# A decoder stack on one core: the order of the routing loop, the layout of its one-hots, an earlier transpose of the experts' rows, and mixture weights split inside their first tile

## The chip, the cores and the metric

The kernel runs on one core of one Trainium2 chip. TensorE (PE) multiplies, VectorE (DVE), ScalarE (ACT) and GpSimd (POOL) do the elementwise work, and SyncE (SP) issues most transfers. The metric is the device time of the whole kernel in microseconds (us); lower is better. Names of engines are those of the profile.

## What is computed

Six residual sublayers run over `x` of 64 x 128 tokens with 256 channels, each on the layernorm of `x`. Two matter here, the feed-forward sublayers, both mixtures of experts:

```python
x = x + attn0(layernorm(x)); x = x + xattn0(layernorm(x), ctx)
# L0 ffn: expert choice, E = 8 experts, F = 1024, each takes k = 8192 / 8 = 1024 tokens
route_prob = softmax(xf @ Ws + bs, axis=-1).T
route_vals, routes = top_k(route_prob, k)
h = gelu(einsum('ekd,edf->ekf', xf[routes], W1) + b1[:, None, :])
out = (einsum('ekf,efd->ekd', h, W2) + b2[:, None, :]) * route_vals[..., None]
final = zeros((N, D)).at[routes.reshape(-1)].add(out.reshape(-1, D))
x = x + final; x = x + linear_attn1(layernorm(x)); x = x + xattn1(ctx, layernorm(x))
# L1 ffn: token choice, E = 16 experts and a shared one, H = 128, K = 8 per token
scores = sigmoid(l2norm(xf) @ l2norm(gate_w).T)
y = einsum('neh,ehd->ned', silu(xf @ w_gate[e]) * (xf @ w_up[e]), w_down[e])
x = x + einsum('ned,ne->nd', y, combine) + silu(xf @ sw_gate) * (xf @ sw_up) @ sw_down
```

## The kernel before

The sublayers are phases that follow one another, with a barrier between them. By the trace they run: attention 0 to 1230 us, cross attention to 1873, **routing** (`route_phase`, L1340) 1877 to 2223, **experts** (`expert_phase`, L1737) to 2660, linear attention to 2955, cross attention to 3472, the load of the token-choice weights to 3518, and the **token-choice mixture** (`moe_phase`, L2017) to the end. In each phase every engine has its own program. The programs are made from one list of steps (`unit` or `tile` for one tile, `pre`, `first`, `body`, `last` for the whole), which `run_units` (L79) gives to each engine; an engine emits only its own part of a step and waits on semaphores for the others. So the list sets the order on each engine, and where a step stands in it decides what queues behind its waits.

**Exact products.** Where f32 precision is wanted, an operand is split in two: a high part (rounded to a format that PE multiplies fast, fp32r in the rows) and a low part, operand minus high. A product is then three matmuls.

**Routing, first part** (steps from L1390). 16 units of 4 batches (512 tokens). `LN1` and `LN2` are the layernorm: DVE's statistics (L1511, L1514, L1518), POOL's reciprocal root (L1442), DVE's normalisation `xn` (L1526) and POOL's store of it (L1448). `T` is PE's 8 transposes of `xn` (L1467), copied out of PSUM by ACT in two halves (L1490, `xnT`). `L` is PE's logits (L1476), 8 matmuls of 8 columns, and DVE's addition of the bias (L1532). A unit's steps are LN1(t+1), LN2(t), T(t), L(t-1), on every engine. The records count a logits matmul in f32 as two, so 8 read as 16.

**Routing, second part** (L1586 to L1733). Softmax over 8 experts gives `prob`, [128 partitions, 64 batches, 8 experts] or 512 values a partition. A search of 30 steps finds each expert's threshold, prefix sums rank the chosen tokens, and a token's rank is cut into `hi` and `lo1` (L1696 to L1701). Tokens are then moved to their slots by a product with one-hots. `hot_hi` (L1710) is the one-hot of `hi`, 8 wide, so 64 x 8 x 8 = 4096 values a partition. `rhs` (L1713, L1714, L1716) is `hot_hi` times five factors: the partition's number, the batch's number (`seqno`) and the three bf16 parts of `prob`, `pparts`, which DVE makes at L1705 and L1707. `hot_lo` (L1720) is the one-hot of `lo1`, made for one batch at a time: 8 experts x 128. For each of 64 batches PE multiplies the 8 experts' `hot_lo` by their part of `rhs`, 40 columns each (`dispatch`, L1626), into one PSUM bank, with two buffers of `hot_lo`.

**Experts.** Each of 8 experts has two tiles of 512 tokens; a tile is 4 rounds k. A round has `H` twice (PE L1904: 6 matmuls each; ACT's gelu L1946; DVE's high and low parts L1973, L1976), then `Y` of the tile before (PE L1916: 24 matmuls; DVE L1985, L1988; POOL's scatter L1871). In round 2 comes `GT`, the transposes of the next tile's gathered rows (PE L1890, ACT's high part L1940, DVE's low part `xgT_low` L1968). In round 1 of an expert's second tile comes `SPW`, the split of the next expert's two weights of 128 x 2048: DVE's casts (L1963) and POOL's subtractions (L1859).

**Token-choice mixture.** `load_moe_weights` calls `load_split` (L141): SP loads all 17 experts' weights in five parts (L156), DVE casts each (L166), POOL subtracts (L173), and the phase ends with a barrier. Then `moe_phase` runs 16 tiles of 512 tokens, each over 17 experts: `GU` (PE L2208, gate and up, 12 matmuls; ACT's silu L2252; DVE's product L2341; ACT's and DVE's split of it L2254, L2343), and `DN` of the expert before (PE L2219, DVE's accumulation L2356). The ten steps `AHEAD` prepare the next tile between the experts: layernorm (LN1, LNV, LN2), the gate's norm (LN3: ACT L2239, POOL `moe_norm` L2153), transposes and their split (XT, XS), the router (RT, RTS, RTK, RTC). Tile 0's ten steps stand alone in `pre`.

## Time and profile before

| | us |
|---|---|
| median of 3 runs | 4792.45 (4790.08 to 4792.87) |
| the profiled execution's own time | 4789.17 |
| its span in the trace | 4787.5 |
| PE busy | 4268.2 (89%) |
| DVE busy | 3217.4 (67%) |
| ACT busy | 2168.5 (45%) |
| POOL busy | 1521.9 (32%) |

The span is the trace of one execution; its own time is 1.7 us longer. Times in rows are from the span's start. The granted clock is a share of TensorE's full rate: 1.00 is 2.4 GHz and 0.50 is 1.2 GHz. A row's "x8" means eight instructions drawn together, with the duration from the first start to the last end, and the bracket gives the engine's idle time before it and what ended that.

### The profile page before, as it was taken

The numbers are of one execution on the slowest core, as the hardware profiler recorded it, in microseconds if no ns is written. First come the engines' busy times: TensorE is split into PE (matmuls) and PEld (weight loads), VectorE is DVE, ScalarE is ACT, GpSimd is POOL, SyncE is SP. The second block draws the span as 40 slices with busy tenths as digits, with TensorE's granted clock in tenths as the row PEclk, the third lists the DMA queues.
The fourth block names the chain that finished last, engine by engine and source line by source line (L and its number), as shares of the span: only waits on it lengthen the run. The fifth ranks groups of instructions, "written<-read, shape, count | busy, mean of one in ns | idle before, by whom it ended". The sixth has DMA issues, their size and how long they took to land. (4 is left out here: it accounts for less than half of the span.)

```text
span 4787.5 us, 113351 instructions
## 1 busy us (share of the span) xinstructions
PE 4268.2 (89%) x39304; PEld 3763.5 (79%) x39304; DVE 3217.4 (67%) x11544; ACT 2168.5 (45%) x5400; POOL 1521.9 (32%) x1492
## 2 busy tenths in 40 slices
PE   5999999999799997527899787999959999999999
PEld 4999999999688886525888676888848888888887
DVE  4555555555577775377777586999857777777776
ACT  2656656556577774101222243888713323323232
POOL 2222222222455554102555354888730000000000
PEclk9999999999999998556999898999979999999999
DMA  2000000000122122201332211222220000000000
GB/s 74 25 23 20 23 23 20 25 21 16 58 64 65 59 59 78 96 0 56 80 89 56 56 67 60 75 79 79 68 71 18 10 19 10 19 10 19 10 14 10
DMA packets 185563, 206.11 MB, mean 43 GB/s; under 512 B 17648, under 2 KB 171648, under 8 KB 185216
## 3 DMA queue, kind: packets, MB, share of 16 engines
q1 hardware_dynamic: 165856, 160.84, 11.1%
q0 software_dynamic: 19456, 41.96, 3.5%
q8 instruction: 154, 2.52, 0.2%
q14 instruction: 97, 0.79, 0.1%
HBM read 144.01 MB, written 58.72 MB: 42 GB/s over the span
## 5 line engine op out<-in xcount | busy, mean ns | idle before, releaser
L407 POOL TENSOR_TENSOR xattn_prob<-xattn_prob,xattn_nmax 128x512 f32<-128x512 f32 x512 | 529.6, 1051 | 314.4 <-DVE xattn_nmax L587 314.4
L587 DVE CUSTOM_DVE_ANT_0 xattn_prob<-xattn_s,xattn_maskadd 128x128 f32<-128x128 f32 x2048 | 453.3, 283 | 21.4 <-PE xattn_s L464 10.2
L874 ACT ACTIVATE attn_prob<-attn_prob,attn_nmax 128x128 f32<-128x128 f32 x1024 | 397.1, 397 | 17.8 <-DVE attn_nmax L914 17.8
L2254 ACT ACTIVATE moe_hT<-moe_h 128x512 fp32r<-128x512 f32 x272 | 172.0, 632 | 502.9 <-DVE moe_h L2341 502.9
L2356 DVE SCALAR_TENSOR_TENSOR moe_acc<-moe_d,moe_comb,moe_acc 128x256 f32<-128x256 f32 x960 | 396.7, 475 | 0.0
L548 ACT ACTIVATE xattn_probT<-xattn_t 128x512 f32<-128x512 f32 x512 | 306.4, 598 | 188.0 <-PE xattn_t L472 183.1
L772 POOL TENSOR_TENSOR attn_prob<-attn_prob,attn_rinv 128x512 f32<-128x512 f32 x256 | 260.0, 1042 | 402.2 <-DVE attn_rinv L920 402.2
L2219 PE MATMUL moe_d<-wdown_high,moe_hT 128*128 128x256 f32 x1088 | 311.9, 287 | 33.6 <-DVE moe_acc L2356 33.2
L538 ACT ACTIVATE xattn_prob<-xattn_prob 128x512 f32<-128x512 f32 x512 | 322.3, 630 | 26.1 <-POOL xattn_prob L407 26.1
L472 PE MATMUL xattn_t<-ident,xattn_prob 128*128 128x128 f32 x2048 | 324.6, 281 | 4.9 <-ACT xattn_probT L548 4.5
L2343 DVE TENSOR_TENSOR moe_hT_lo<-moe_h,moe_hT 128x512 fp32r<-128x512 f32 x272 | 188.3, 692 | 190.0 <-ACT moe_hT L2254 190.0
L2219 PE MATMUL moe_d<-wdown_low,moe_hT 128*128 128x256 f32 x1088 | 303.8, 279 | 0.0
L2219 PE MATMUL moe_d<-wdown_high,moe_hT_lo 128*128 128x256 f32 x1088 | 303.7, 279 | 0.0
L842 PE MATMUL attn_m<-attn_xnT_high,wqkv_high 128*128 128x256 f32 x1024 | 299.8, 293 | 2.9 <-DVE attn_xnT_low L954 2.1
L464 PE MATMUL xattn_s<-xattn_kT,xattn_qT 64*128 64x128 f32 x4096 | 298.7, 286 | 3.1 <-ACT xattn_qT L559 1.2
L2159 POOL DMA_DIRECT2D out<-moe_acc x16 | 12.7, 791 | 905.9 <-DVE moe_acc L2360 905.9
L2252 ACT ACTIVATE moe_sg<-moe_g 128x512 f32<-128x512 f32 x272 | 162.8, 599 | 299.9 <-PE moe_g L2208 299.9
L842 PE MATMUL attn_m<-attn_xnT_low,wqkv_high 128*128 128x256 f32 x1024 | 290.9, 284 | 0.0
L842 PE MATMUL attn_m<-attn_xnT_high,wqkv_low 128*128 128x256 f32 x1024 | 290.8, 284 | 0.0
L464 PEld LDWEIGHTS xattn_s<-xattn_kT,xattn_qT 64*128 64x128 f32 x4096 | 249.9, 188 | 47.0 <-issue 28.8
L2341 DVE TENSOR_TENSOR moe_h<-moe_u,moe_sg 128x512 f32<-128x512 f32 x272 | 187.4, 689 | 143.7 <-PE moe_u L2208 97.4
L885 ACT ACTIVATE attn_probT<-attn_t 128x512 f32<-128x512 f32 x256 | 152.8, 597 | 286.1 <-PE attn_t L814 286.1
(351 smaller groups left out, 13429.8 us busy)
## 6 DMA issues: line engine op xcount, KB each, us to landing
xattn_cs<-ctx SPq DMA_DIRECT2D x64, 256.0 KB, 3.1
x_after_xattn<-xattn_xout SPq DMA_DIRECT2D x128, 128.0 KB, 2.1
expert_w_full<-L_ffn_W SPq DMA_DIRECT2D x16, 1024.0 KB, 6.6
attn_xs<-x SPq DMA_DIRECT2D x32, 256.0 KB, 2.7
attn_xres<-x SPq DMA_DIRECT2D x64, 128.0 KB, 2.1
x_after_attn<-attn_xout SPq DMA_DIRECT2D x64, 128.0 KB, 1.7
xattn_xs<-x_after_attn SPq DMA_DIRECT2D x32, 256.0 KB, 3.1
xattn_maskraw<-mask_Bx1xSxS_ik SPq DMA_DIRECT2D x64, 128.0 KB, 2.5
```

Of the source, the lines that this page charges most:

```text
L407: nc.gpsimd.tensor_tensor(prob[g][:, hs, :], prob[g][:, hs, :], nmax[g][:, hs].unsqueeze(2).to_broadcast([P, 4, P]), ALU.subtract).then_in ...
L464: mm = nc.tensor.matmul(s_ps[g % 2][j][:, P * kk:P * kk + P], qT[u][rows, kk, g % 2, cols], kT[u][rows, g % 2, cols], start=True, stop=True)
L472: mm = nc.tensor.transpose(t_ps[:, P * i:P * i + P], prob[g][:, head, :], ident)
L538: nc.scalar.activation(prob[g][:, hs, :], prob[g][:, hs, :], ACT.Exp, scale=-1.0).then_inc(s_exp, 1)
L548: nc.scalar.activation(probT[g % 2][h][:, :, :].rearrange("p h q -> p (h q)"), t_ps[:, :], ACT.Copy).then_inc(s_ptc, 1)
L587: nc.vector.tensor_tensor_reduce(out=prob[g][:, head, :], in0=s_ps[g % 2][head // 4][:, P * (head % 4):P * (head % 4) + P], in1=maskadd[u] ...
L772: nc.gpsimd.tensor_tensor(prob[g][:, hs, :], prob[g][:, hs, :], rinv[g][:, hs].unsqueeze(2).to_broadcast([P, 4, P]), ALU.mult).then_inc(s_ ...
L842: mm = nc.tensor.matmul(t[:, D * c2:D * c2 + D], wt[:, c, P * ch:P * ch + P].bitcast(F32R), x[:, c, :].bitcast(F32R), start=(n == 0), stop ...
L874: nc.scalar.activation(prob[g][:, head, :], prob[g][:, head, :], ACT.Exp, scale=-1.0, bias=nmax[g][:, head:head + 1], accum_out=rsum[g][:, ...
L2219: mm = nc.tensor.matmul(dps[b // 2][:, D * (b % 2):D * (b % 2) + D], h[j][:, P * b:P * b + P].bitcast(F32R), w[:, e, :].bitcast(F32R), sta ...
L2343: nc.vector.tensor_tensor(hT_lo[j][:, :].bitcast(F32R), h_whole[j][:, :], hT[j][:, :], ALU.subtract).then_inc(s_h, 1)
L2356: ins = nc.vector.scalar_tensor_tensor(acc[u][:, b, :], dps[b // 2][:, D * (b % 2):D * (b % 2) + D], comb[u][:, b, e:e + 1], base[:, b, :] ...
```

## The change

Four edits that do not depend on one another.

**1. Routing's logits ahead of the transposes.** PE's program alone puts L(t-1) in front of T(t); all other engines keep their order.

**2. One-hots with the experts innermost.** `hot_hi`, `rhs`, `hot_lo`, `hi` and `lo1` get the 8 experts as their last axis. POOL first writes three constants out over the experts (`iota1_e`, `iotahi_e`, `seqno_e`), and makes `pparts` after `prob`, which DVE did; DVE waits for both (`s_wide`, `s_parts`). PE now reads an expert's columns with a step of 8 elements, which is 16 bytes.

**3. `GT` stands in round 0** of a tile, not in round 2, on all engines.

**4. `load_moe_weights` and its barrier are gone.** A step `SPW(e)` in `moe_phase` loads one expert's three weights of 128 x 256 (SP, into a ring of 4 raw tiles), copies their high parts (ACT) and subtracts (POOL). SPW(0) stands behind LNV and SPW(1) behind LN3 in `pre`, SPW(e+2) behind GU(e) in tile 0. PE waits in tile 0 for an expert's low parts before its GU.

```diff
-        def unit(t, nxt, there):
+        def unit(t, nxt, there, early):
             u = t % 2
+            logits = [("L", 1 - u)] if there else []
             s = [("LN1", (t + 1) % NX)] if nxt else []
-            return s + [("LN2", u, t % NX), ("T", u)] + ([("L", 1 - u)] if there else [])
+            return s + (logits if early else []) + [("LN2", u, t % NX), ("T", u)] + ([] if early else logits)
...
-                run_units(pe, emit, kinds, pre, first, body, turns, last, [])
+                run_units(pe, emit, kinds, *program(True))
...
+            @block.gpsimd
+            def _(pool):
+                nc.gpsimd.tensor_copy(iota1_e[:, :, :], iota1[:, :].unsqueeze(2).to_broadcast([P, P, E])).then_inc(s_wide, 1)
...
+                pool.wait_ge(s_prob, 1)
+                left, n_part = prob, 0
+                for n in range(3):
+                    nc.gpsimd.tensor_copy(pparts[n][:, :, :], left[:, :, :]).then_inc(s_parts, 1)
...
+                        nc.gpsimd.tensor_tensor(prest[n][:, :, :], left[:, :, :], pparts[n][:, :, :], ALU.subtract).then_inc(s_parts, 1)
...
                     for e in range(E):
-                        mm = nc.tensor.matmul(lps[0][:, W * e:W * e + W], hot_lo[u][:, e, :],
-                                              rhs[:, bass.ds(b, 1), e, :, :].rearrange("p a n h -> p (a n h)"),
+                        mm = nc.tensor.matmul(lps[0][:, W * e:W * e + W], hot_lo[u][:, :, e],
+                                              rhs[:, bass.ds(b, 1), :, :, e].rearrange("p a n h -> p (a n h)"),
...
-                nc.vector.tensor_copy(hi[:, :, :], hi_i[:, :, :])
+                nc.vector.tensor_copy(hi[:, :, :].rearrange("p b e -> p e b"), hi_i[:, :, :])
...
+                over = lambda t: t.unsqueeze(2).to_broadcast([P, NB, HI, E])
+                dve.wait_ge(s_wide, 3)
+                seq(nc.vector.tensor_tensor(hot_hi[:, :, :, :], iotahi_e[:, :, :].unsqueeze(1).to_broadcast([P, NB, HI, E]), over(hi[:, :, :]), ALU.is_equal))
...
+                dve.wait_ge(s_parts, 5)
...
-                    nc.vector.tensor_tensor(hot_lo[u][:, :, :], iota1[:, :].unsqueeze(1).to_broadcast([P, E, P]),
-                                            lo1[:, :, bass.ds(b, 1)].to_broadcast([P, E, P]), ALU.is_equal).then_inc(s_hot, 1)
+                    nc.vector.tensor_tensor(hot_lo[u][:, :, :], iota1_e[:, :, :], lo1[:, bass.ds(b, 1), :].to_broadcast([P, P, E]),
+                                            ALU.is_equal).then_inc(s_hot, 1)
...
-                if k == TC - 2 and nxt_tile:
+                if k == 0 and nxt_tile:
                     s.append(("GT", (nt // 2) % 2, nt % 2))
...
                 s.append(("GU", u, e))
+                if not prev and e + 2 < X:
+                    s.append(("SPW", e + 2))
...
         pre = [(k, 0) for k in AHEAD]
+        pre[4:4] = [("SPW", 1)]
+        pre[2:2] = [("SPW", 0)]
...
+                        wait(sp, s_wl, 3 * (e - RING + 1))
+                        for (full, _, _), src in zip(expert_weights(e), expert_sources(e)):
+                            sp.dma_start(full, src).then_inc(s_raw[e % RING], 16)
...
+                            pool.wait_ge(s_wh, 3 * e + n + 1)
+                            nc.gpsimd.tensor_tensor(low.bitcast(F32R), full, high, ALU.subtract).then_inc(s_wl, 1)
...
+                            pe.wait_ge(s_wl, 3 * e + 3)
...
+                        act.wait_ge(s_raw[e % RING], 48 * (e // RING + 1))
+                        for full, high, _ in expert_weights(e):
+                            nc.scalar.activation(high.bitcast(F32R), full, ACT.Copy).then_inc(s_wh, 1)
```

Three places in the engines' orders show it. The first is PE at the start of the routing's first part, before:

```order
2121 L1467 MATMUL route_t<-ident,route_xn 128x128 x16
2122 L1476 MATMUL route_l<-route_ws,route_xnT 128x8 x8
2123 L1467 MATMUL route_t<-ident,route_xn 128x128 x8
2124 L1476 MATMUL route_l<-route_ws,route_xnT 128x8 x8
2125 L1467 MATMUL route_t<-ident,route_xn 128x128 x8
2126 L1476 MATMUL route_l<-route_ws,route_xnT 128x8 x8
```

and after:

```order
2121 L1472 MATMUL route_t<-ident,route_xn 128x128 x8
2122 L1481 MATMUL route_l<-route_ws,route_xnT 128x8 x8
2123 L1472 MATMUL route_t<-ident,route_xn 128x128 x8
2124 L1481 MATMUL route_l<-route_ws,route_xnT 128x8 x8
2125 L1472 MATMUL route_t<-ident,route_xn 128x128 x8
2126 L1481 MATMUL route_l<-route_ws,route_xnT 128x8 x8
```

The `x16` before is the transposes (`route_t`) of units 0 and 1 in a row, so each unit's logits (`route_l`) stand behind the next unit's transposes; now logits and transposes alternate from the start, and a unit's logits stand directly behind its own transposes. The loop in the middle goes on in either order.

The second is DVE at an expert change. Before, from the end of round 0 of an expert's second tile:

```order
1730 L1985 TENSOR_TENSOR expert_yb<-expert_y,expert_b_1 128x256
1731 L1988 TENSOR_SCALAR expert_yo<-expert_yb,expert_val 128x256
1732 L1963 CAST expert_w_high<-expert_w_full 128x2048 x2
1733 L1973 CAST expert_hT_high<-expert_hidden 128x512
1734 L1976 TENSOR_TENSOR expert_hT_low<-expert_hidden,expert_hT_high 128x512
1735 L1973 CAST expert_hT_high<-expert_hidden 128x512
1736 L1976 TENSOR_TENSOR expert_hT_low<-expert_hidden,expert_hT_high 128x512
1737 L1985 TENSOR_TENSOR expert_yb<-expert_y,expert_b_1 128x256
1738 L1988 TENSOR_SCALAR expert_yo<-expert_yb,expert_val 128x256
1739 L1968 TENSOR_TENSOR expert_xgT_low<-expert_g,expert_xgT_high 128x512 x2
1740 L1973 CAST expert_hT_high<-expert_hidden 128x512
1741 L1976 TENSOR_TENSOR expert_hT_low<-expert_hidden,expert_hT_high 128x512
```

and after, from the same place, with the lines of the changed kernel:

```order
1719 L2009 TENSOR_TENSOR expert_yb<-expert_y,expert_b_1 128x256
1720 L2012 TENSOR_SCALAR expert_yo<-expert_yb,expert_val 128x256
1721 L1992 TENSOR_TENSOR expert_xgT_low<-expert_g,expert_xgT_high 128x512 x2
1722 L1997 CAST expert_hT_high<-expert_hidden 128x512
1723 L2000 TENSOR_TENSOR expert_hT_low<-expert_hidden,expert_hT_high 128x512
1724 L1997 CAST expert_hT_high<-expert_hidden 128x512
1725 L2000 TENSOR_TENSOR expert_hT_low<-expert_hidden,expert_hT_high 128x512
1726 L2009 TENSOR_TENSOR expert_yb<-expert_y,expert_b_1 128x256
1727 L2012 TENSOR_SCALAR expert_yo<-expert_yb,expert_val 128x256
1728 L1987 CAST expert_w_high<-expert_w_full 128x2048 x2
1729 L1997 CAST expert_hT_high<-expert_hidden 128x512
1730 L2000 TENSOR_TENSOR expert_hT_low<-expert_hidden,expert_hT_high 128x512
```

The two operations on `expert_xgT_low` stood behind the casts of the weights and a round behind them, and now stand a round ahead of the casts.

The third is POOL at the start of the token-choice phase. Before:

```order
559 L2137 MEMSET moe_power 128x4
560 L2138 MEMSET moe_root 128x4
561 L2142 TENSOR_TENSOR moe_gnorm<-moe_gss,moe_root 16x1
562 L2149 TENSOR_TENSOR moe_rstd<-moe_var,moe_power 128x4
563 L2153 TENSOR_TENSOR moe_norm<-moe_ss,moe_root 128x4
```

and after:

```order
565 L2179 TENSOR_TENSOR moe_gnorm<-moe_gss,moe_root 16x1
566 L2186 TENSOR_TENSOR moe_rstd<-moe_var,moe_power 128x4
567 L2195 TENSOR_TENSOR moe_wgate_low<-moe_w_raw,moe_wgate_high 128x2x128
568 L2195 TENSOR_TENSOR moe_wup_low<-moe_w_raw,moe_wup_high 128x2x128
569 L2195 TENSOR_TENSOR moe_wdown_low<-moe_w_raw,moe_wdown_high 128x256
570 L2195 TENSOR_TENSOR moe_wgate_low<-moe_w_raw,moe_wgate_high 128x2x128
571 L2195 TENSOR_TENSOR moe_wup_low<-moe_w_raw,moe_wup_high 128x2x128
572 L2195 TENSOR_TENSOR moe_wdown_low<-moe_w_raw,moe_wdown_high 128x256
573 L2190 TENSOR_TENSOR moe_norm<-moe_ss,moe_root 128x4
574 L2195 TENSOR_TENSOR moe_wgate_low<-moe_w_raw,moe_wgate_high 128x2x128
```

`moe_norm`, of tile 0's prologue, stands behind six subtractions of weights.

## Rows read from the trace of the kernel before

**Rows 1.** busy us (instructions) of PE, PEld, DVE, ACT, POOL; granted clock; DMA share; GB/s.

```profile
2015.00:2031.00 16.00, 13.78 (x64) 13.59 (x64) 2.24 (x8) 2.39 (x4) 2.14 (x3) 0.50 0.19 66
...
2340.00:2343.00 3.00, 2.58 (x6) 2.11 (x7) 2.90 (x7) 0.00 (x0) 1.44 (x1) 0.50 1.05 379
3480.00:3520.00 40.00, 0.00 (x0) 0.00 (x0) 15.12 (x5) 0.14 (x1) 31.61 (x7) 0.50 0.52 148
```

**Rows 2.** start, duration, operation, idle before: one unit of the route loop.

```profile
1960.11 1.96 PE L1467 MATMUL route_t<-ident,route_xn 128*128 128x128 f32 x8 [4.81 <-DVE route_xn L1526]
...
1961.87 3.42 PE L1476 MATMUL route_l<-route_ws,route_xnT 128*128 128x8 f32 x16
1962.11 0.60 ACT L1490 ACTIVATE route_xnT<-route_t 128x512 f32<-128x512 f32 x1 [0.26 <-PE route_t L1467]
...
1969.44 1.97 PE L1467 MATMUL route_t<-ident,route_xn 128*128 128x128 f32 x8 [4.16 <-DVE route_xn L1526]
```

**Rows 3.** the same view: the loop's first transposes, its last, and the last logits.

```profile
1891.00 1.94 PE L1467 MATMUL route_t<-ident,route_xn 128*128 128x128 f32 x8 [17.80 <-DVE route_xn L1526]
...
2022.38 1.97 PE L1467 MATMUL route_t<-ident,route_xn 128*128 128x128 f32 x8 [1.58 <-DVE route_xn L1526]
...
2024.14 6.83 PE L1476 MATMUL route_l<-route_ws,route_xnT 128*128 128x8 f32 x32
```

**Rows 4.** the same view: DVE as it makes probability parts and one-hots.

```profile
2111.39 0.43 DVE L1705 CAST route_pparts<-prob 128x512 bf16<-128x512 f32 x1
...
2114.22 4.43 DVE L1710 TENSOR_TENSOR route_hot_hi<-route_iotahi,route_hi 128x4096 bf16<-128x4096 bf16 x1
2118.68 1.29 DVE L1713 TENSOR_SCALAR route_rhs<-route_hot_hi,route_pcol 128x4096 bf16<-128x4096 bf16 x1
```

**Rows 5.** the same view: the dispatch's first eight matmuls, and two pairs of its loop.

```profile
2138.63 0.45 PE L1626 MATMUL route_l<-route_rhs,route_hot_lo 128*128 128x40 bf16 x8 [32.75 <-DVE route_hot_lo L1720]
...
2161.92 2.23 PE L1626 MATMUL route_l<-route_rhs,route_hot_lo 128*128 x16 [0.39 <-DVE route_hot_lo L1720]
2163.17 2.36 DVE L1720 TENSOR_TENSOR route_hot_lo<-route_iota,route_lo 128x1024 bf16<-128x1024 bf16 x2 [0.25 <-PE route_l L1626]
...
2164.53 2.23 PE L1626 MATMUL route_l<-route_rhs,route_hot_lo 128*128 x16 [0.39 <-DVE route_hot_lo L1720]
```

**Rows 6.** the same view: DVE, POOL and PE at an expert change; last, a row of waits.

```profile
2326.71 9.86 DVE L1973 CAST expert_hT_high<-expert_hidden 128x512 fp32r<-128x512 f32 x1
...
2339.00 1.28 DVE L1968 TENSOR_TENSOR expert_xgT_low<-expert_g,expert_xgT_high 128x512 fp32r<-128x512 f32 x2
...
2326.94 9.34 POOL L1859 TENSOR_TENSOR expert_w_low<-expert_w_full,expert_w_high 128x2048 fp32r<-128x2048 f32 x2
...
2335.50 0.28 PE L1916 MATMUL expert_y<-expert_w_low,expert_hT_high 128*128 128x256 f32 x1
2340.41 0.79 PE L1904 MATMUL expert_h<-expert_xgT_high,expert_w_high 128*128 128x512 f32 x1 [4.63 <-DVE expert_xgT_low L1968]
...
2345.57 0.28 PE L1916 MATMUL expert_y<-expert_w_high,expert_hT_high 128*128 128x256 f32 x1
...
PE expert_h L1904 <- DVE expert_xgT_low L1968: 33.3, 7, 5.4
```

**Rows 7.** the same view: load of the token-choice weights, and the stage behind it.

```profile
3475.35 0.84 SPq L156 DMA_DIRECT2D moe_weights_full<-L_ffn_w_gate  x1
...
3518.30 0.34 SPq L2123 DMA_DIRECT2D moe_gate<-L_ffn_gate_w  x1
...
3535.51 0.77 PE L2208 MATMUL moe_g<-moe_xnT_hi,wgate_high 128*128 128x512 f32 x1
```

**Rows 8.** durations by line (min/median/max ns), the nearest to what is added.

```profile
L554 ACT ACTIVATE xattn_oT_high<-xattn_oN x128: 405/408/417, 1272.0 to 3469.5; 128x256 fp32r<-128x256 f32 x128
...
L416 POOL TENSOR_TENSOR xattn_oT_low<-xattn_oN,xattn_oT_high x128: 724/735/744, 1273.1 to 3470.0; 128x256 fp32r<-128x256 f32 x128
...
L1674 DVE TENSOR_TENSOR route_more<-prob,route_thr x1: 1068/1068/1068, 2095.2 to 2095.2; 128x512 bf16<-128x512 f32 x1
```

More of the change, by code:

```diff
@@ L1427, in emit @@
                     ran(wk, s)
-                run_units(sp, emit, kinds, pre, first, body, turns, last, [])
+                run_units(sp, emit, kinds, *program(False))
             @block.gpsimd
@@ L1449, in emit @@
                     ran(wk, s)
-                run_units(pool, emit, kinds, pre, first, body, turns, last, [])
+                run_units(pool, emit, kinds, *program(False))
                 for u in range(2):
@@ L1491, in emit @@
                     ran(wk, s)
-                run_units(act, emit, kinds, pre, first, body, turns, last, [])
+                run_units(act, emit, kinds, *program(False))
             @block.vector
@@ L1534, in emit @@
                     ran(wk, s)
-                run_units(dve, emit, kinds, pre, first, body, turns, last, [])
+                run_units(dve, emit, kinds, *program(False))
         top = sb("top", [P, NB])
@@ L1583, in route_phase @@
         s_flags, s_ranks = sem("flags_made"), sem("rank_sums_made")
+        s_wide, s_parts = sem("constants_widened"), sem("prob_parts_made")
         s_seq = sem("selection_chain")
@@ L2065, in moe_phase @@
         xnT_hi = [sb(f"xnT_hi{u}", [P, DC, Q * P]) for u in range(2)]
+        RING = 4
+        raw = [sb(f"w_raw{n}", [P, 3, D]) for n in range(RING)]
+        highs, lows = ([sb(f"w{n}_{part}", shape) for n, shape in (("gate", [P, DC, X, P]), ("up", [P, DC, X, P]), ("down", [P, X, D]))]
+                       for part in ("high", "low"))
         (wg_lo, wu_lo, wd_lo), (wg_hi, wu_hi, wd_hi) = lows, highs
@@ L2430, in build @@
             cross_phase(nc, "xattn1", "plain", x4, x5, a["ctx_1024"], mask, ident[:, :], pw, qmask[:, :])
-        with ExitStack() as inner:
-            highs, lows = ([sb(f"w{n}_{part}", shape, c=inner) for n, shape in
-                            (("gate", [P, DC, E1 + 1, P]), ("up", [P, DC, E1 + 1, P]), ("down", [P, E1 + 1, D]))] for part in ("high", "low"))
-            load_moe_weights(nc, a, lows, highs)
-            moe_phase(nc, x5, a["out"], ident[:, :], a["L1_ffn_gate_w"], lows, highs, E1)
+        moe_phase(nc, x5, a["out"], ident[:, :], a["L1_ffn_gate_w"],
+                  [(a[f"L1_ffn_w_{n}"], a[f"L1_ffn_sw_{n}"]) for n in ("gate", "up", "down")], E1)
 def buckets(rel):
```

83 lines of the change are left out of this document (46 added, 37 removed).

## The prediction

> **What bounds the kernel now.** I read the page first: PE is busy for 89% of the span, so in most phases only fewer or faster matmuls would help. The change touches none of those. I then asked in which stretches PE is not the bound, with the windows and with the rows in order of time. There are four such places, and the edits are at them. (1) The last stretch of the routing loop [rows 1]: in 16 us PE is busy for 13.78, but at clock 0.50, that is 1.2 GHz; over a whole unit the pattern is different [rows 2]: transposes at 1960.11, logits at 1961.87 for 3.42, and then 4.16 of idle until `xn` is there. (2) DVE makes one-hots alone [rows 4, 5]. (3) At an expert change PE sits idle for 4.63 and then runs at 0.50 [rows 1, 6]. (4) The load of the mixture's weights [rows 1, 7]: in 40 us PE does nothing and POOL 31.61. The reader is to see that in (2) and (4) nothing else runs, so what is saved there is saved from the whole; in (1) and (3) a chain passes from engine to engine.
>
> **Part 1, logits first.** Before, a unit is a closed chain [rows 2]: T starts at 1960.11, the old unit's L ends at 1961.87 + 3.42 = 1965.29, then DVE adds the bias, and only behind that makes the next unit's statistics and `xn`, 4.15 later, at 1969.44. One turn is 9.33. The DVE chain waits for an L that stands behind T. After, the L that DVE waits for stands a unit earlier on PE. PE's own turn is then: T's start to the end of the second copy, 1962.11 + 0.60 - 1960.11 = 2.60; the wake-up, 0.1 by estimate; its L, 3.3 (3.42 less a modelled tail). That is 6.0. On DVE the order is as before: the bias of L(t-2), statistics, `xn` of unit t, 4.15 from the end of L(t-2) to where T(t) can start. But PE asks for that `xn` only when L(t-1) ends, a whole turn of 6.0 after L(t-2) did. So 1.8 of slack is left, and PE's chain is the bound. Transfers: 1 MB in and out per unit is 175 GB/s at 6.0; 379 GB/s is seen at an expert change [rows 1].
> T of unit 0 stays at 1891.00; 15 turns of 6.0 give T of unit 15 at 1981.0, and its L ends 6.1 later, at 1987.1. Before, these were 2022.38 and 2024.14 + 6.83 = 2030.97 [rows 3]. **-43.9**. If each turn were held by DVE at 6.5, it is -36; if PE's clock rose, below, -71.
> The clock: from 2022.38 to 2030.97 T and two L run with no gap, as they would now, and the window that holds them shows 0.50 throughout [rows 1, 3]. I take 0.50 for the new loop.
>
> **Part 2, one-hots.** Products of two bf16 tensors of 4096 take 4.43, the one-source product of the same size 1.29 [rows 4]. What experts-innermost gives is that both sources are read in runs of consecutive elements rather than repeated ones. The ends for a product are 1.29 and 4.43; I take half of 4.3 and a fixed 0.13, 2.29, because the one-source row reads one tensor with both ports and the other needs two: five products, 5 x (4.42 - 2.29) = -10.7 (ends -15.7 and 0). `pparts` leaves DVE: 2114.22 - 2111.39 = -2.8; POOL makes it during the threshold search, where it is idle. `hi` and `lo1` are written with a step; a strided comparison of 512 takes 1.07 [rows 8], against 0.69 for plain ones, so +0.6 (ends 0 and 1.5). POOL beside DVE and the waits: +1 (0 to 3).
> As the Trainium skill has it (Advanced Engine Details and Errata, VectorE Performance Modes), the mode of two elements a cycle from one read port wants 16-bit data and unit stride; its table (VectorE: DVE Perf Modes, The perf-mode tier table) caps a product of two bf16 tensors at twice the base rate, 1224 ns for 2048 elements. By it the five would take 2.4 each and part 2 would be 0.5 smaller; the 1.29 row is a one-source form, as that table allows.
> Dispatch: a pair of batches takes 2164.53 - 2161.92 = 2.61 [rows 5]. In it DVE makes a one-hot in 1.18, and PE waits 0.39 for it. PE's 16 matmuls take 2.23 there, 0.14 each, where eight in the prologue with fixed addresses take 0.45: in the loop the sequencer's address arithmetic sets their pace, not the array. So when DVE's 1024-element product falls to 0.69, PE's own 2.15 and its loop turn remain: 2.40 a pair. 31 pairs x -0.215 = -6.7 (ends -14 and -0.5), and one-hots outside the loop -1.
> Sum of part 2: -10.7 - 2.8 + 0.6 + 1 - 6.7 - 1 = **-19.6** (ends -33 and +1).
>
> **Part 3, `GT` two rounds earlier.** At an expert change [rows 6] DVE's cast of one `hT_high` takes 9.86, where the larger two-source `xgT_low` takes 0.64, since POOL's two subtractions of 128x2048 run beside it, 2326.94 to 2336.28. All of DVE behind it is late, `xgT_low` of the next tile last, 2339.00 to 2340.28, and PE's H starts at 2340.41 after 4.63 of idle; the waits' row has this 7 times, 33.3 in all. The clock is 0.50 behind the gap [rows 1]: H's 12 matmuls take 2345.57 - 2340.41 = 5.16. With `xgT_low` made before the casts, H waits only for POOL's low parts. These start 0.8 later than now, since two rounds' DVE work now includes `xgT_low`: end 2337.1, H at 2337.2. Then a new wait comes: PE's H ends at 2340.0 (12 matmuls at 0.23: 0.43 at clock 0.50, scaled), and Y of the old tile needs the last `hT_low`, which DVE, still catching up, gives at about 2342.1, while Y starts at 2345.57 in the trace. That is -3.4. It holds if the gaps before H (2335.78 to 2337.2) and before Y (2.1) leave the clock up; if not, 12 matmuls at twice the time give some 1.6 back, -1.8. I take -2.3 x 7 = **-16** (ends -9, all gaps slow; and -30, PE idle gone but for 0.3).
>
> **Part 4, weights in the first tile.** 3518.30 - 3475.35 = -43.0 goes [rows 7]. What was behind it stays: 3518.30 to 3535.51, 17.2 of prologue, from the gate's load to the first GU. New on its path: POOL's `moe_norm` stands behind SPW(0) and SPW(1), six subtractions at 0.73 [rows 8], 4.4 of POOL's time, of which I let most fit beside ACT's square sums, for which it waits anyway; one load's latency; DVE beside POOL. +1.5 (0 to 5). In tile 0 an expert costs ACT 3 x 0.41 and POOL 3 x 0.73 = 2.2 [rows 8], beside 4.6 us of PE per expert ((4787.5 - 3535.51) / (16 x 17)), so PE leads: +1.5 (0 to 5, were DVE held as in part 3). Three transfers an expert are 0.4 MB per 4.6 us, 85 GB/s, hidden. **-40** (-43 to -33).
>
> **The sum.** -43.9 - 19.6 - 16 - 40 = -119.5. From the profiled execution's own 4789.2: 4669.7. The median is 3.3 above that execution: **4673**.
>
> **Rivals.**
> A, all as above: 4673, its own range 4650 to 4695.
> B, the clock rises in the routing loop, since PE now has shorter gaps. For it: gaps fall from 4.16 to 0.7 a unit; against: 0.50 in the gapless stretch [rows 1, 3]. A turn of 4.2 in place of 6.0 (T and L at half, ACT and DVE as now) bound by DVE's 4.15: another -27, so 4646.
> C, the other side: reading one expert out of eight makes PE's operands strided, 16 bytes from one element to the next, for 128 columns of weights and 40 of data. It slows the matmuls of the dispatch; against it, PE has slack between them (0.14 each by the sequencer, 0.056 in the prologue [rows 5]), and no row reads with such a step. It decides from the price at which 32 pairs eat 119.5: 119.5/32 = 3.7 more than 2.61, so 0.39 a matmul in place of 0.14. The nearest row is DVE's strided one [rows 8], 1.5 times the plain; by it a matmul of 0.056 would become 0.09 and stay hidden. At 0.40 a matmul a pair takes 6.4 in place of 2.4, and the result is 4673 + 32 x 4.0 = 4801, slower than before. A partial case, 0.2 a matmul, is +26.
> The Trainium skill (SBUF — State Buffer, Door 1: The DMA port swizzle) speaks against this change here: lines of memory are 16 bytes, and each access to a new one pays a penalty; with a step of 16 bytes every element does. No run here shows it for PE.
> D, the split in tile 0 drags: one small DVE operation took 9.86 beside POOL once per expert [rows 6]. If POOL's 3 subtractions an expert hold DVE 1.2 of their 2.2 in 17 experts, tile 0 is +20, so 4693.
> E, `xgT_low` no longer last, but PE's clock or the scatter takes its place: part 3 is 0, 4689.
> F, DVE's two-source product does not gain from the layout (each run is 8 elements, the middle axis repeated): parts 2's products and dispatch fall away, +17, 4690.
>
> **How the numbers follow.** A 0.68; B 0.10; C 0.03, of which 0.015 slower than before; D 0.11; E 0.04; F 0.04. The range takes B at its near half and D, E, F: 4638 to 4700, with 0.15 left outside. A measurement of this kernel can tell 0.2%, 9.6 us, from no change; all but C are below 4783. Faster 0.97, same 0.01, slower 0.02.
>
> **What would show it.** Part 1: T to T 6.0 us, clock 0.50, last logits near 1987. Part 2: the 4096-element products at 2.3, pairs at 2.40, and PE matmuls still 0.14 apart; a longer spacing shows C. Part 3: the row of waits on `xgT_low` gone, H behind POOL's `w_low`, Y behind `hT_low`. Part 4: first GU 17 to 20 us after the last attention phase's barrier, tile 0 within 3 us of the time of tile 1. The prediction is wrong if tile 0 is over 10 us longer, if a pair is over 2.61, or if the clock in the routing loop is not 0.50.

## The result

The changed kernel takes 4681.1 us (median of 4 runs, 4679.4 to 4683.9) against 4792.7 (4 runs, 4790.1 to 4793.4): ratio 0.977, 95% interval 0.975 to 0.979. The forecast was 4673 in a range of 4638 to 4700. The profiled execution took 4679.4, its span is 4677.7, 109.8 less than before. Cutting both spans at the same instructions shows where that is from:

| Stretch | before | after | difference | forecast |
|---|---|---|---|---|
| ahead of the routing (unchanged code) | 1876.6 | 1878.0 | +1.4 | 0 |
| routing, to the last bias addition | 154.6 | 112.1 | -42.5 | -43.9 |
| routing, search to the end | 192.3 | 179.6 | -12.7 | -19.6 |
| experts, to the last `hT_low` | 433.6 | 414.5 | -19.1 | -16 |
| linear and cross attention (unchanged) | 814.8 | 816.0 | +1.2 | 0 |
| from there to the first GU | 63.7 | 22.4 | -41.3 | -41.5 |
| tile 0 of the mixture | 82.3 | 85.4 | +3.1 | +1.5 |
| the other 15 tiles and the end | 1169.7 | 1169.8 | +0.1 | 0 |

The 1.4 and 1.2 us of the unchanged stretches lie within what runs differ by there: the routing starts at 1874.7 to 1878.7 in the traces behind this document. From the page's head:

```profile
PE 4271.4 (91%) x39303; PEld 3779.4 (81%) x39304; DVE 3164.5 (68%) x11534; ACT 2182.3 (47%) x5451; POOL 1537.8 (33%) x1546
...
PEclk9999999999899999556999898999989999999999
```

PE's busy time is nearly what it was (4268.2 before); what is gone is waiting, but for the experts, where the matmuls got faster too (below). Two of the clock's slices read 5, half rate, and a third 6: they are the routing's.

**The routing loop after**, in order of time (start, duration, operation, idle before), one unit:

```profile
1941.07 1.95 PE L1472 MATMUL route_t<-ident,route_xn 128*128 128x128 f32 x8
...
1943.06 0.60 ACT L1495 ACTIVATE route_xnT<-route_t 128x512 f32<-128x512 f32 x1 [0.26 <-PE route_t L1472]
...
1943.78 3.58 PE L1481 MATMUL route_l<-route_ws,route_xnT 128*128 128x8 f32 x16 [0.76 <-ACT route_xnT L1495]
...
1947.21 1.95 PE L1472 MATMUL route_t<-ident,route_xn 128*128 128x128 f32 x8
1947.52 0.19 DVE L1537 TENSOR_TENSOR route_logit<-route_l,route_bs 128x32 f32 x1 [2.27 <-PE route_l L1481]
```

These answer to [rows 2]. The transposes start at 1941.07, the second copy ends at 1943.66, 2.59 later, the logits start 0.12 after it, and the next transposes at 1947.21 with no idle bracket: a turn of 6.14, in place of 9.33, and PE waits only 0.76 of it, for ACT's copy. DVE's bias addition at 1947.52 is now beside the transposes, not ahead of them.

**The one-hots after**, DVE in order of time:

```profile
2069.07 1.30 DVE L1727 CAST route_hi<-route_hi_i 128x512 bf16<-128x512 int32 x1
...
2070.65 2.42 DVE L1729 SCALAR_TENSOR_TENSOR route_lo<-route_lo_f,route_sel 128x512 bf16<-128x512 f32 x1
2073.11 2.29 DVE L1733 TENSOR_TENSOR route_hot_hi<-route_iotahi_e,route_hi 128x4096 bf16<-128x4096 bf16 x1
```

The two-source products of 4096 take 2.29 in place of 4.43 [rows 4], as forecast. The writes with a step do not: `hi` 1.30 where the same cast took 0.43, `lo1` 2.42 where it took 0.69. **The dispatch after:**

```profile
2086.31 1.45 PE L1654 MATMUL route_l<-route_rhs,route_hot_lo 128*128 128x40 bf16 x16 [21.24 <-DVE route_hot_lo L1743]
...
2090.72 2.28 PE L1654 MATMUL route_l<-route_rhs,route_hot_lo 128*128 x16 [0.32 <-issue]
2092.05 0.69 DVE L1743 TENSOR_TENSOR route_hot_lo<-route_iota_e,route_lo 128x1024 bf16<-128x1024 bf16 x1 [0.80 <-PE route_l L1654]
...
2093.32 2.27 PE L1654 MATMUL route_l<-route_rhs,route_hot_lo 128*128 x16 [0.32 <-issue]
```

DVE's product of 1024 has fallen from 1.18 to 0.69, and now idles. But the pair takes 2093.32 - 2090.72 = 2.60, where it took 2.61 [rows 5]. The idle of 0.32 ahead of PE's row is `issue`: it waits for no one. And the first sixteen matmuls took 1.45, where eight took 0.45.

**An expert change after**, DVE, POOL and PE, and two rows of the waits over the whole phase:

```profile
2271.26 9.83 DVE L1997 CAST expert_hT_high<-expert_hidden 128x512 fp32r<-128x512 f32 x1
...
2271.49 9.30 POOL L1883 TENSOR_TENSOR expert_w_low<-expert_w_full,expert_w_high 128x2048 fp32r<-128x2048 f32 x2
...
2281.13 0.49 PE L1928 MATMUL expert_h<-expert_xgT_high,expert_w_high 128*128 128x512 f32 x1 [1.67 <-POOL expert_w_low L1883]
...
2285.86 0.38 PE L1940 MATMUL expert_y<-expert_w_high,expert_hT_high 128*128 128x256 f32 x1 [1.73 <-DVE expert_hT_low L2000]
...
2537.93 0.80 PE L1928 MATMUL expert_h<-expert_xgT_high,expert_w_high 128*128 128x512 f32 x1 [2.48 <-POOL expert_w_low L1883]
```

```profile
PE expert_h L1928 <- POOL expert_w_low L1883: 17.0, 8, 5.2
...
PE expert_y L1940 <- DVE expert_hT_low L2000: 10.9, 6, 1.9
```

This answers to [rows 6]. The cast is held as before (9.83), but H no longer waits for the row's low part: it waits for POOL's `w_low`, 1.67 here (17.0 in 8 waits, of which one, 5.2, is at the phase's start), and starts a matmul every 0.23 at clock 1.00. Y then waits for `hT_low`, 10.9 in 6. Both waits are the ones forecast, at 1.7 and 1.8 in place of 1.4 and 2.1. From the end of the old tile's Y to the next Y it is 6.40 (2285.86 - 2281.13 + 1.67), where it was 9.79. The last change is another: the gap ahead of H is 2.48, and H begins at half rate (0.80 for the first matmul).

How much of that is waiting and how much clock, the windows over the whole stretch tell, with the busy time of PE, PEld, DVE, ACT and POOL, then the clock. Before, and after:

```profile
2223.40:2657.70 434.30, 381.70 (x2330) 343.98 (x2331) 298.56 (x430) 106.89 (x161) 236.63 (x155) 0.92 0.34 79
```

```profile
2169.65:2584.84 415.19, 373.07 (x2330) 336.43 (x2331) 298.93 (x430) 106.84 (x161) 238.93 (x155) 0.96 0.36 83
```

The same 2330 matmuls take 8.6 less, at a mean clock of 0.96 in place of 0.92, and PE idles 10.5 less (42.1 in place of 52.6).

**The mixture's start after:**

```profile
3403.58 0.35 SPq L2155 DMA_DIRECT2D moe_gate<-L_ffn_gate_w  x1
...
3411.47 0.74 POOL L2195 TENSOR_TENSOR moe_wgate_low<-moe_w_raw,moe_wgate_high 128x256 fp32r<-128x256 f32 x1
...
3411.55 3.00 DVE L2349 TENSOR_SCALAR moe_xn<-moe_xs,moe_mv,moe_rstd 128x256 f32<-128x256 f32 x4 [1.14 <-POOL moe_rstd L2186]
...
3422.51 0.77 PE L2253 MATMUL moe_g<-moe_xnT_hi,moe_wgate_high 128*128 128x512 f32 x1
```

The load of 43 us is gone [rows 7]. The first GU is 18.93 behind the phase's start, where it was 17.21: DVE's normalisation takes 3.00, where it took 1.38, beside POOL's first subtractions.

### The profile page after: what moved, and what is told of

It reads as the page before. It is cut to its first block and busy times, and to the rows that moved or that the text cites. A ratio compares the mean times of both kernels' runs of the same rounds, so it can differ in the third digit from the quotient of the medians.

```text
span 4677.7 us, 113482 instructions
## 1 busy us (share of the span) xinstructions
PE 4271.4 (91%) x39303; PEld 3779.4 (81%) x39304; DVE 3164.5 (68%) x11534; ACT 2182.3 (47%) x5451; POOL 1537.8 (33%) x1546
## 5 line engine op out<-in xcount | busy, mean ns | idle before, releaser
L874 ACT ACTIVATE attn_prob<-attn_prob,attn_nmax 128x128 f32<-128x128 f32 x1024 | 397.1, 397 | 17.8 <-DVE attn_nmax L914 17.8
L2264 PE MATMUL moe_d<-moe_wdown_high,moe_hT 128*128 128x256 f32 x1088 | 314.1, 289 | 32.9 <-DVE moe_acc L2406 31.6
L2264 PE MATMUL moe_d<-moe_wdown_high,moe_hT_lo 128*128 128x256 f32 x1088 | 307.7, 283 | 0.0
L2264 PE MATMUL moe_d<-moe_wdown_low,moe_hT 128*128 128x256 f32 x1088 | 307.5, 283 | 0.0
L2201 POOL DMA_DIRECT2D out<-moe_acc x16 | 12.7, 795 | 863.4 <-DVE moe_acc L2410 863.4
```

The lines of the kernel that those rows point to most:

```text
L874: nc.scalar.activation(prob[g][:, head, :], prob[g][:, head, :], ACT.Exp, scale=-1.0, bias=nmax[g][:, head:head + 1], accum_out=rsum[g][:, ...
L2264: mm = nc.tensor.matmul(dps[b // 2][:, D * (b % 2):D * (b % 2) + D], h[j][:, P * b:P * b + P].bitcast(F32R), w[:, e, :].bitcast(F32R), sta ...
```

## Experiments

**Each part undone.** Four kernels are the changed one with one part put back, by the diff above in reverse.

> The changed kernel with part 1 undone: PE's logits stand behind the next unit's transposes again. Theory (the chain on DVE sets the turn): T to T goes from 6.1 back to 9.3 us, the first part of the routing from 112.1 to 154.6, and the kernel is 42.5 us slower than the changed one, near 4723.5. Rival (the four parts are not independent: part of the gain belongs to what else changed in the phase): less than 38.

> The changed kernel with part 2 undone: experts not innermost, pparts on DVE. Theory from the two traces (products and pparts -13.5, strided writes +2.7, the dispatch's pair unchanged at 2.6): 12.7 us slower than the changed one, near 4694. Rival (the size I forecast, with 6.7 from the dispatch): 19.6 slower, near 4701.

> The changed kernel with part 3 undone: the transposes of the next tile's rows are back in round 2. Theory: PE waits for the low part of the rows again, 7 times, with the clock at 0.50 behind each; 19 us slower than the changed one, near 4700. Rival (only the idle time counts, the clock does not fall): 7 x 1.4 = 10 slower, near 4691.

> The changed kernel with part 4 undone: the mixture's weights are loaded and split in a stage of their own. Theory: 43.0 of load comes back, 1.7 of the prologue and 3.1 of tile 0 go: 38 slower than the changed one, near 4719. Rival (the 3.1 of tile 0 is not from the split but from the clock): 41 slower, and tile 0 stays at 85.4 us.

| Undone | median, us | over 4681.1 | theory | ratio to before (interval) |
|---|---|---|---|---|
| 1, logits first | 4722.5 | +41.4 | +42.5 | 0.986 (0.984 to 0.987) |
| 2, layout | 4694.0 | +12.9 | +12.7 | 0.979 (0.978 to 0.981) |
| 3, `GT` in round 0 | 4699.8 | +18.7 | +19 | 0.981 (0.980 to 0.983) |
| 4, weights in tile 0 | 4719.0 | +37.9 | +38 | 0.985 (0.983 to 0.986) |

The four add up to 110.9; the whole change is worth 111.6. The kernel before, run beside each of the kernels of this section, had medians from 4790.8 to 4794.4, so a difference between two of them is good to some 3 us. Within that the parts do not depend on one another, and the cut of the traces is right part by part. Each came out at its theory and none at its rival: 41.4 and not under 38, 12.9 and not 19.6, 18.7 and not 10 (so what part 3 gave is more than the idle time), 37.9 and not 41. With part 1 undone the transposes wait for `xn` as before:

```profile
1960.54 1.97 PE L1467 MATMUL route_t<-ident,route_xn 128*128 128x128 f32 x8 [4.81 <-DVE route_xn L1526]
...
1969.88 1.97 PE L1467 MATMUL route_t<-ident,route_xn 128*128 128x128 f32 x8 [4.16 <-DVE route_xn L1526]
```

With part 3 undone the row of waits of [rows 6] is back (33.3 before):

```profile
PE expert_h L1927 <- DVE expert_xgT_low L1991: 33.4, 7, 5.4
```

In part 4 the question was tile 0. The windows over tile 0 give busy time of PE, PEld, DVE, ACT and POOL, then the clock. First the changed kernel, then the one with part 4 undone:

```profile
3422.50:3507.90 85.40, 81.79 (x449) 69.69 (x450) 59.64 (x153) 40.37 (x96) 36.90 (x47) 0.96 0.20 57
```

```profile
3465.30:3547.90 82.60, 80.93 (x449) 68.87 (x450) 58.45 (x153) 27.23 (x51) 2.01 (x2) 0.97 0.02 7
```

With the split made ahead, tile 0 is 82.6 again, so its 2.8 to 3.1 are from the split: PE idles 3.6 in place of 1.7, and 0.9 more of it is busy, at a clock of 0.96 for 0.97. DVE is busy for only 1.2 more, so POOL's subtractions hardly hold it there. The rival, in which tile 0 would have stayed, is wrong.

**Why the dispatch did not get faster.** DVE needs half the time, and the pair takes what it took. Either PE's sequencer is the bound (it works out addresses from the loop's register for 16 matmuls and turns the loop), or PE reads the strided operands slowly, so that the new layout gave with one hand and took with the other. Two kernels write the loop out with fixed addresses, one in the new layout and one in the old:

```diff
-                with pe.Fori(1, NB // 2 - 1) as i:
-                    for u in range(2):
-                        dispatch(2 * i + u, u, False, False, 2 * i + (u + 1))
+                for b in range(2, NB - 2):
+                    dispatch(b, b % 2, False, False, b + 1)
...
-                with dve.Fori(1, NB // 2) as i:
-                    for u in range(2):
-
-                        dve.wait_ge(s_used, 2 * i + (u - 1))
-                        hots(2 * i + u, u)
+                for b in range(2, NB):
+                    dve.wait_ge(s_used, b - 1)
+                    hots(b, b % 2)
```

> The changed kernel with the dispatch's loop over batches written out on PE and DVE (64 batches, fixed addresses). Theory A (a pair took 2.60 after the change as before since PE's sequencer works out addresses for 16 matmuls, 0.14 each, and turns the loop, 0.32): a pair takes 1.4 to 1.6 us, 31 x 1.1 = 34 us faster than the changed kernel, near 4647. Theory B (the strided operands are what holds PE at 2.60, in place of DVE): a pair stays at 2.6, no change, 4681.

> The same writing-out on the kernel with the old layout (part 2 undone, 4694 as measured). Theory A: DVE's product of 1.18 to 1.22 a batch is left as the bound, a pair 2.4 to 2.5, 3 to 6 us faster, near 4689. So layout and writing-out are worth little each and 34 together. Theory B: the old layout had PE unhindered, so the gain is as large as with the new one or larger.

| | old layout | new layout |
|---|---|---|
| loop | 4694.0 | 4681.1 |
| written out | 4683.8 | 4651.6 |

Ratios to before of the two written out: 0.978 (0.976 to 0.979) and 0.971 (0.970 to 0.973). New layout, written out:

```profile
2089.09 1.45 PE L1654 MATMUL route_l<-route_rhs,route_hot_lo 128*128 128x40 bf16 x16 [0.16 <-DVE route_hot_lo L1742]
2089.96 1.31 DVE L1742 TENSOR_TENSOR route_hot_lo<-route_iota_e,route_lo 128x1024 bf16<-128x1024 bf16 x2 [0.29 <-PE route_l L1654]
...
2090.71 1.46 PE L1654 MATMUL route_l<-route_rhs,route_hot_lo 128*128 128x40 bf16 x16 [0.17 <-DVE route_hot_lo L1742]
```

Old layout, written out:

```profile
2109.61 15.98 DVE L1724 TENSOR_TENSOR route_hot_lo<-route_iota,route_lo 128x1024 bf16<-128x1024 bf16 x14
...
2110.89 0.45 PE L1631 MATMUL route_l<-route_rhs,route_hot_lo 128*128 128x40 bf16 x8 [0.69 <-DVE route_hot_lo L1724]
```

Theory A holds, with a pair just above the 1.4 to 1.6 expected. With fixed addresses it takes 1.62 in the new layout (2090.71 - 2089.09), 29.5 us in all where 34 were expected. In the old one PE has its eight matmuls done in 0.45 and waits 0.69 each time for DVE, which works without a gap (14 in 15.98): a pair is 2.28. The gain of 10.2 there is more than the 3 to 6 expected, since I had let DVE's chain keep a wait that fixed addresses took away too. The layout is worth 12.9 with the loop and 32.2 without it, and the two together 42.4 (4694.0 - 4651.6), where I expected 34: the layout's gain in the dispatch was there, and hidden behind PE's sequencer. The trace of the kernel before already had a sign of it. Beside the matmuls of [rows 5] runs the row of their weight loads:

```profile
2161.91 2.12 PEld L1626 LDWEIGHTS route_l<-route_rhs,route_hot_lo 128*128 128x128 bf16 x16 [0.50 <-issue]
```

It names `issue` where the row of the matmuls names DVE.

**What a strided operand costs PE.** 128 extra matmuls ahead of the dispatch, at fixed addresses, 32 of each kind:

```diff
+                for lo_ap, rhs_ap in ((flat_lo[:, 0:P], flat_rhs[:, 0:W]),
+                                      (hot_lo[0][:, :, 0], flat_rhs[:, 0:W]),
+                                      (flat_lo[:, 0:P], rhs[:, 0, :, :, 0].rearrange("p n h -> p (n h)")),
+                                      (hot_lo[0][:, :, 0], rhs[:, 0, :, :, 0].rearrange("p n h -> p (n h)"))):
+                    for _ in range(32):
+                        nc.tensor.matmul(kps[:, P:P + W], lo_ap, rhs_ap, start=True, stop=True)
```

> The changed kernel with 128 extra matmuls of the dispatch's shape (bf16, 128 columns of weights, 40 of data, fixed addresses) ahead of the dispatch, their results unused: 32 with both operands contiguous, 32 with the weights read in steps of 16 bytes, 32 with the data so, 32 with both. Theory (the strided read costs PE something, hidden in the loop): 0.056 us each for contiguous, as in the old layout's first eight (0.45), and 0.09 for both strided, as in the new layout's first sixteen (1.45); the order of the middle two tells which operand it is. Rival (the first matmuls after a wait look slow for another reason): all four the same.

The windows all begin ahead of the first of them, so that x counts the matmuls started by the window's end (busy time of PE, clock, DMA share, GB/s behind):

```profile
2084.50:2085.08 0.58, 0.25 (x8) 0.50 0.00 0
2084.50:2085.83 1.33, 1.00 (x30) 0.50 0.00 0
2084.50:2086.33 1.83, 1.50 (x39) 0.50 0.00 0
2084.50:2087.33 2.83, 2.50 (x55) 0.50 0.00 0
2084.50:2088.33 3.83, 3.50 (x71) 0.50 0.00 0
2084.50:2089.33 4.83, 4.50 (x84) 0.50 0.01 3
2084.50:2091.08 6.58, 6.25 (x107) 0.50 0.01 2
2084.50:2092.33 7.83, 7.50 (x122) 0.50 0.01 2
```

All are of one execution. 22 in 0.75 us are 0.034 each with both contiguous; 16 in 1.00 are 0.063 with the weights in steps of 16 bytes; 13 in 1.00 are 0.077 with the data so; 15 in 1.25 are 0.083 with both. So the step on both operands makes a matmul cost two and a half times as much. In the kernel's loop none of it shows, as the sequencer takes 0.13 to 0.14 a matmul there; written out it does, as sixteen matmuls then take 1.45 of a pair's 1.62. My 0.056 for the old layout was a misreading: the 0.45 of eight holds the last one's own length of 0.20. This is also what the Trainium skill would have (SBUF — State Buffer, Door 1: The DMA port swizzle): each access to a new 16-byte line pays. The trace agrees, by 0.034 against 0.083.

**Can the routing loop go faster, and does the clock rise?** This kernel has PE's old order and takes away the cause of its wait on DVE instead: the bias addition of a unit stands one unit later on DVE.

```diff
+            def late(t, nxt, there):
+                return ([("LN1", (t + 1) % NX)] if nxt else []) + [("LN2", t % 2, t % NX)] + ([("L", t % 2)] if there else [])
...
-                run_units(pe, emit, kinds, *program(True))
+                run_units(pe, emit, kinds, *program(False))
...
-                run_units(dve, emit, kinds, *program(False))
+                run_units(dve, emit, kinds, *late_program())
```

> The changed kernel with PE's transposes ahead of the logits again, as before the change, but with DVE's addition of the bias moved a unit later instead, so that neither engine waits for a chain. Theory (clock stays at 0.50): PE runs without a gap, T 1.73 and L 3.4, a turn of 5.2 in place of 6.1: 14 us faster than the changed kernel, near 4667. Rival (without gaps the clock rises to full in this loop): a turn of about 4.1, set by DVE, 30 us faster, near 4651, and later parts of the routing may gain too.

It takes 4665.8 (ratio 0.974, 0.972 to 0.975), 15.3 less than the changed kernel. Two transposes, and the window over 70 us of the loop:

```profile
1939.11 1.95 PE L1481 MATMUL route_t<-ident,route_xn 128*128 128x128 f32 x8
...
1944.12 1.95 PE L1481 MATMUL route_t<-ident,route_xn 128*128 128x128 f32 x8
```

```profile
1900.00:1970.00 70.00, 70.00 (x337) 70.00 (x336) 42.75 (x173) 16.72 (x28) 24.68 (x25) 0.50 0.51 177
```

A turn is 5.01, and PE is busy for 70.00 of 70 us, with the clock at 0.50 from end to end. So the rival with a risen clock is out: it was not the gaps that kept this loop at 1.2 GHz. What does keep it there no run here tells.

**What holds DVE at an expert change.** POOL's two subtractions and DVE's cast end together, so one holds the other. Does a cast get in between two POOL instructions? First the subtraction is cut in 16 pieces:

```diff
-                            nc.gpsimd.tensor_tensor(t[u][1][:, :, :].bitcast(F32R), full[:, :, :], t[u][0][:, :, :], ALU.subtract).then_inc(s_wl, 1)
+                            flat = [x.rearrange("p a b -> p (a b)") for x in (t[u][1][:, :, :], full[:, :, :], t[u][0][:, :, :])]
+                            for q in range(0, DC * F, 256):
+                                ins = nc.gpsimd.tensor_tensor(flat[0][:, q:q + 256].bitcast(F32R), flat[1][:, q:q + 256], flat[2][:, q:q + 256], ALU.subtract)
+                            ins.then_inc(s_wl, 1)
```

> The changed kernel with POOL's subtraction of the experts' weights in 16 pieces of 256 elements in place of 2 of 2048. Theory (a POOL instruction holds DVE's cast until it ends, so a cast gets in between pieces): the cast of 9.86 falls to under 2, DVE keeps up, PE's gaps at an expert change shrink from 1.7 + 1.9 to under 2 together, POOL needs a little longer: 7 x 1 to 2 = 7 to 14 us faster, near 4671. Rival (DVE and POOL share a port however the work is cut, and the held one waits for the whole row of pieces): no change, and POOL's extra starts make it up to 10 us slower.

```profile
2270.67 11.72 DVE L2000 CAST expert_hT_high<-expert_hidden 128x512 fp32r<-128x512 f32 x1
...
2270.90 11.20 POOL L1885 TENSOR_TENSOR expert_w_low<-expert_w_full,expert_w_high 128x256 fp32r<-128x256 f32 x16
```

It takes 4695.6 (0.980, 0.979 to 0.982), 14.5 more. The cast is held 11.72, for all of POOL's 16 pieces, though 15 ends of an instruction lie in it. The theory is wrong in that form: it is not the instruction that holds, but POOL's uninterrupted row. The rival had that right, and only its loss (up to 10) was too small. The next kernel sets POOL's two subtractions apart, by cutting the step instead: the first weight is split where it was, the second in round 1 of the new expert's first tile.

```diff
                 if k == 1 and half == 1 and nxt_expert:
                     s.append(("SPW", 1 - u))
+                if k == 1 and half == 0 and prev:
+                    s.append(("SPB", u))
...
-                                pe.wait_ge(s_wl, wk.count("EX", 0, 2))
+                                pe.wait_ge(s_wl, wk.count("EX", 0, 2) - 1)
...
                             wait(pe, s_hc, wk.count(k, TC, FC // TC))
+                            if half == 0:
+                                pe.wait_ge(s_wl, wk.count("EX", 0, 2))
```

> The changed kernel with an expert's weight split cut in two steps: the first weight where it was, the second a half tile and more later, in round 1 of the new expert's first tile. The pieces in the run before were no use, since DVE's cast was held for the whole row of POOL's 16 instructions (11.72 us). Theory (DVE is held as long as POOL goes from one instruction to the next with no wait, and let in when POOL waits): the cast is held about 4.7 twice instead of 9.8 once, DVE catches up between, and PE's gaps at an expert change (1.7 + 1.9) go: 7 x 2.5 to 3.6 = 18 to 25 us faster than the changed kernel, near 4660. Rival (each hold, however short, makes PE wait, as PE is fed by DVE every round): twice a smaller gap, within 5 us of 4681.

```profile
2266.96 5.20 POOL L1885 TENSOR_TENSOR expert_w_low<-expert_w_full,expert_w_high 128x2048 fp32r<-128x2048 f32 x1
...
2267.01 5.45 DVE L2002 CAST expert_hT_high<-expert_hidden 128x512 fp32r<-128x512 f32 x1 [0.20 <-ACT expert_hidden L1974]
...
2314.55 6.01 DVE L2005 TENSOR_TENSOR expert_hT_low<-expert_hidden,expert_hT_high 128x512 fp32r<-128x512 f32 x1
```

```profile
2170.80:2561.63 390.83, 366.48 (x2330) 332.00 (x2331) 303.74 (x430) 106.94 (x161) 247.03 (x155) 0.97 0.38 88
```

```profile
PE expert_y L1944 <- DVE expert_hT_low L2005: 8.8, 6, 1.6
```

It takes 4655.1 (0.971, 0.969 to 0.973), 26.0 less than the changed kernel. A subtraction holds DVE 5.45 in a cast, and 6.01 in a two-source product. The 18 to 25 expected are reached, but not quite in the way of the theory. Of the two gaps at an expert change only H's is gone, with its 11.8 in 7 waits. Y's is left, 8.8 in 6 waits where it was 10.9: one of the two holds still makes PE wait 1.3 to 1.6, as the rival had it. The windows over the whole stretch, set beside those of the changed kernel above, give the rest: 24.4 less in all, of which 17.8 is idle time (also 3.7 at the phase's start, as PE waits there for the first weight alone) and 6.6 is matmuls, since the clock no longer falls at the last changes (mean 0.97 for 0.96). The rival's size, within 5 us of 4681, is out. The Trainium skill has the interface as a shared one (GPSIMD Engine Reference, 1. Specifications): the two engines contend where DVE runs in a two-port mode or reads two inputs from SBUF. The trace agrees, the cast being held 5.45 and the two-source product 6.01; that the hold lasts over a whole row of POOL's instructions is what the 11.72 adds.

**All together**, with two small edits more:

```diff
-        slot = sb("slot", [P, E, NB], I32)
+        slot = sb("slot", [P, NB, E], I32)
...
-                seq(nc.vector.tensor_copy(slot[:, :, :], rank[:, :, :]))
+                seq(nc.vector.tensor_copy(slot[:, :, :].rearrange("p b e -> p e b"), rank[:, :, :]))
...
-                nc.vector.tensor_copy(hi[:, :, :].rearrange("p b e -> p e b"), hi_i[:, :, :])
+                nc.vector.tensor_copy(hi[:, :, :], hi_i[:, :, :])
...
                         e = s[1]
+                        if e == 0:
+                            pool.wait_ge(s_ln, 2)
                         for n, (full, high, low) in enumerate(expert_weights(e)):
```

> The changed kernel with what the runs pointed to, together: dispatch written out (-29.5 as measured alone), DVE's bias addition a unit later (-15.3), the expert split in two steps (-26.0), and two small ones new here: POOL waits for tile 0's normalised rows before it subtracts the first mixture weights (the normalisation back from 3.00 to 1.4 us, -1.6), and the slots' rank is turned to experts-innermost in its first cast, so that later operations write without a step (hi 1.30 to 0.43, lo1 2.42 to 1.07, the first cast 0.43 to 1.3: -1.4). Theory (the places are in different stages, so the gains add): 4681.1 - 73.8 = 4607. Rival (the gains meet at shared waits, or the clock falls where PE waited less before): less than 60 in all, above 4621.

4608.3 us (5 runs, 4605.4 to 4611.1), ratio to before 0.962 (0.960 to 0.963), 72.8 less than the changed kernel where the sum of the parts is 73.8. The gains add; the rival is wrong. The small ones:

```profile
2053.72 0.62 DVE L1732 CAST route_slot<-route_rank 128x512 int32<-128x512 f32 x1
...
2055.18 0.43 DVE L1735 CAST route_hi<-route_hi_i 128x512 bf16<-128x512 int32 x1
...
2055.97 1.03 DVE L1737 SCALAR_TENSOR_TENSOR route_lo<-route_lo_f,route_sel 128x512 bf16<-128x512 f32 x1
```

```profile
3340.27 1.38 DVE L2362 TENSOR_SCALAR moe_xn<-moe_xs,moe_mv,moe_rstd 128x256 f32<-128x256 f32 x4 [1.14 <-POOL moe_rstd L2197]
```

Turning the layout in the first cast costs 0.19 there (0.62, an int32 write with a step of 32 bytes, against 0.43) and gives `hi` 0.43 and `lo1` 1.03 back, where the step is on the reading side. The normalisation is 1.38 again.

## Why the prediction was right, and where it was not

**Part 1** held by its mechanism and nearly by its size: 6.14 a turn for 6.0 (from the logits' start to the next transposes it is 3.43, where I took 3.3), -42.5 for -43.9, and undoing it costs 41.4. The bound I named, PE's own chain, is the one in the rows. The clock stayed at 0.50, as I took from the window of [rows 1], and the late-addition run shows it for 70 us.

**Part 2** had one step wrong and one mis-sized. The products (2.29) and `pparts` (-2.8) are as forecast. The step that failed is "PE's own 2.15 and its loop turn remain: 2.40 a pair": a pair takes 2.60, so the loop's turn is 0.45 and not 0.25, and the dispatch gave 1.9 in all for 7.7. PE's sequencer, which I had named as the bound after the change, was level with DVE's chain already before it: judged by the 2.60 and 2.61, the row that reads "PE waits 0.39 for DVE" hid that PE's next pair could have begun only 0.01 earlier. The products took 2.29 and not the 2.4 of the other estimate, which had doubled a fixed part along with the rest (0.69 for 1024 elements and 2.29 for 4096 leave 0.16 fixed). The mis-sized term is the strided writes: +2.8 for +0.6, above my upper end of 1.5, since I took it from a strided read [rows 8]; writing bf16 with a step costs more than reading with one. Together 5.8 + 2.2 make up the 6.9 missing, less the 1 that I had allowed for POOL.

**Part 3** held: the two waits forecast are the two in the trace. At the change shown the clock stayed up, and the -3.4 worked out for that case is what the rows give (6.40 for 9.79). The last change, with H at half rate behind a gap of 2.48, gave less, and in all it is -19.1 for -16, or 2.7 a change. The -2.3 I took was a middle between the clock's staying up and its falling at every change; that the changes turned out mixed is luck.

**Part 4** held: -43 of load, +1.7 on the prologue (by the normalisation beside POOL, not by the norm behind the six subtractions, which waits only 0.54 for ACT), and +3.1 in tile 0 for +1.5, inside its bounds. The sign I gave for it, tile 0 within 3 us of tile 1, failed: tile 0 is 85.4 and tile 1 is 76.6. It was a bad sign, since before the change they were 82.3 and 76.4 already.

**The rivals.** B, a risen clock: out. C, strided reads: real as a price, 0.083 for 0.034, but far from the 0.39 at which it would have decided, and hidden by the loop. D, a dragging tile 0: 3.1, not 20. E is out, as part 3 undone costs 18.7. F is out by the products at 2.29, though its other half, no gain in the dispatch, came true for another reason. The spans miss the sum by 9.7 (-109.8 for -119.5): 6.9 is part 2, 1.6 tile 0, 1.4 part 1, 2.9 the unchanged stretches and the rest, less 3.1 from part 3. The median misses by 8.1, since it lies 1.7 above its profiled execution where I had allowed 3.3.

## What to carry to other kernels

Where two engines hand work to each other in a loop, work out both engines' own turn, the sequencer's addresses and the loop's turn among them, before crediting a gain to either: here halving DVE's work in the dispatch gave 1.9 us with the loop in place, and the new layout was worth 19.3 more once the loop was written out (32.2 against 12.9). Before moving work between engines, ask which operation stands behind a wait on another engine's program: both orders of the routing loop were cured by letting an engine wait for something a unit older. And where POOL's work holds DVE, set its parts well apart; cutting it into smaller pieces that follow one another made it worse. Whether a short pause between pieces would do was not run.
